# Four units to one store of edge sums, sixteen steps to one store of counts, score products left in PSUM, and one buffer for the positions

**Profile.** One profiled execution on the slowest core, in us unless ns is written; L12 is line 12 of the kernel. 1 busy time (PEld: TensorE's weight loads), 2 busy tenths in 40 slices (PEclk: granted clock), 3 DMA queues, 4 the chain that ended last, 5 costly groups with the idle time before them and its releaser, 6 DMA issues. The chain is left out here.

```text
span 7707.5 us, 52760 instructions
## 1 busy us (share of the span) xinstructions
PE 3404.0 (44%) x13794; PEld 2133.8 (28%) x13796; DVE 4170.3 (54%) x5389; ACT 1512.3 (20%) x3071; POOL 4139.8 (54%) x4239
## 2 busy tenths in 40 slices
PE   4465555553555566564323333323333323333354
PEld 2254444442444454432111111111111111111121
DVE  4566566564656656554434444434445434445588
ACT  0111111111111111100222222222222222222221
POOL 0465555533655655411766665676665576666221
PEclk7666666675766666687555655656555655565577
DMA  0455555534555555353322322222222222233152
GB/s 21 141 159 151 150 156 151 153 90 132 154 151 148 159 154 150 106 198 113 96 81 89 97 92 86 83 85 92 90 91 92 77 88 89 90 94 96 42 194 76
DMA packets 539815, 878.22 MB, mean 114 GB/s; under 512 B 85125, under 2 KB 382577, under 8 KB 531358
## 3 DMA queue, kind: packets, MB, share of 16 engines
q0 software_dynamic: 167968, 479.61, 21.0%
q1 hardware_dynamic: 371576, 395.35, 16.3%
HBM read 553.95 MB, written 320.67 MB: 113 GB/s over the span
## 5 line engine op out<-in xcount | busy, mean ns | idle before, releaser
L1241 POOL DMA_INDIRECT big<-h_tab,big x2352 | 2251.9, 957 | 1142.2 <-issue 837.4
L635 POOL DMA_INDIRECT big<-kv_tab,big x1664 | 1638.4, 985 | 1159.9 <-DVE big L814 703.9
L1281 PE MATMUL psum<-big 128*128 128x512 f32 x1176 | 1051.9, 1048 | 2265.5 <-issue 1152.1
L1307 DVE TENSOR_TENSOR psum<-psum,big 128x1024 f32<-128x1024 f32 x294 | 553.7, 1883 | 1787.7 <-remote 829.8
L1281 PEld LDWEIGHTS psum<-big 128*128 128x128 f32 x1176 | 332.7, 312 | 2822.6 <-issue 1593.1
L1258 ACT COPY big<-big 128x1024 f32<-128x1024 f32 x294 | 568.8, 1935 | 2515.8 <-DVE big L1301 1970.5
L720 PE MATMUL psum<-big 128*128 128x128 bf16 x1408 | 568.2, 404 | 958.9 <-ACT big L674 473.6
L764 PE MATMUL psum<-big 128*128 128x136 f32 x3328 | 778.8, 392 | 184.1 <-DVE big L845 102.6
L674 ACT COPY big<-psum 125x128 f32<-125x128 f32 x1408 | 377.4, 268 | 2124.8 <-remote 1135.5
L764 PEld LDWEIGHTS psum<-big 128*128 128x128 f32 x3328 | 670.5, 282 | 247.1 <-issue 206.2
L809 DVE TENSOR_TENSOR big<-psum,big 128x512 f32<-128x512 f32 x416 | 286.8, 689 | 769.1 <-remote 645.8
(11 more groups left out here) (389 smaller groups left out, 3329.7 us busy)
## 6 DMA issues: line engine op xcount, KB each, us to landing
run_tab<-big SPq DMA_DIRECT2D x294, 512.0 KB
snap_tab<-big SPq DMA_DIRECT2D x176, 448.0 KB
item_tab<-big SPq DMA_DIRECT2D x208, 272.0 KB
big<-loc_tab SPq DMA_DIRECT2D x104, 512.0 KB
big<-h_tab,big POOLq DMA_INDIRECT x2352
big<-kv_tab,big POOLq DMA_INDIRECT x1664
snap_tab<-big SPq DMA_DIRECT2D x176, 52.0 KB
kv_tab<-big SPq DMA_DIRECT2D x10, 640.0 KB
```

What stands on the lines that cost most here:

```text
L635: nc.gpsimd.indirect_dma_start(out=kv[:, b % SLOTS, k, :], out_offset=None, in_=kv_tab, in_offset=bass.IndirectOffsetOnAxis(ap=src_item[:, ...
L1241: nc.gpsimd.indirect_dma_start(out=got[j % RING][:, k * D:(k + 1) * D], out_offset=None, in_=h_tab, in_offset=bass.IndirectOffsetOnAxis(ap ...
L1281: ins_ = nc.tensor.matmul(bank[2 * (j % DEEP) + k][:, :], ea_T[j % DEEP], w_blocks[:, k * 512:(k + 1) * 512], start=True, stop=True)
L1307: nc.vector.tensor_tensor(by_feature(msg[j % DEEP]), by_feature(msg[j % DEEP]), got[j % RING].rearrange("p (t f) -> p f t", f=D), ALU.add) ...
```

**Timings so far.**

| | us |
|---|---|
| median of 3 runs (7667.94 to 7688.51) | 7687.65 |
| the profiled execution's own time | 7709.24 |
| its span | 7707.5 |
| VectorE busy in the span | 4170.3 |
| GpSimd busy in the span | 4139.8 |
| TensorE busy (matmul) in the span | 3404.0 |
| VectorE busy in 250 to 1650 us (1400 us of the first `conv_edges`) | 827.10 |
| VectorE busy in 3700 to 4700 us (1000 us of the first `gine_edges`) | 472.86 |

**Reference program.**

```python
# layer 0, twice: attention over incoming edges
alpha = sum(q[dst] * k[src], -1) * SCALE          # 8 heads of 16
a = exp(alpha - segment_max(alpha, dst)[dst]); a = a / segment_sum(a, dst)[dst]
out = segment_sum(v[src] * a[:, :, None], dst) + x @ sw + sb
# layer 2, three times: messages with edge attributes
m = relu(h[src] + ea) * edge_atten
aggr = segment_sum(m, dst)
```

**Modification.** In `gine_edges` the four row buffers of one unit become two of four units, and one store takes four units (the last one takes two). In `conv_edges` the copies of the counts get 32 places in place of 16, and a store takes 16 of them in place of 8. The room comes from two places: the products of q and k are written over q in its PSUM bank, and `loc_row` has one buffer in place of two, so that its load waits for the one-hots of the load just before it. TensorE may write a q bank again only when the reduction of it is done. `LAST` is the place of the last copy of the counts; in `conv_finish` one of two scratch areas is moved to where `snaps` and what follows it end, and `gine_nodes` reads the last row from where the last store took it.

```diff
+PLACES = 32
-        snaps = take(16 * P)
+        snaps = take(PLACES * P)
...
-                loc_row = [here(4 * PAIR).bitcast(BF) for _ in range(2)]
+                loc_row = here(4 * PAIR).bitcast(BF)
-                prod = [here(512) for _ in range(2)]
...
                             if (t + 11) % 4 == 0 and 0 <= k < 2 * GI:
-                                later(sp, hotT_done, k - 1)
-                                sp.dma_start(loc_row[k % 2], loc_tab[8 * k:8 * (k + 1), :]...).then_inc(loc_in[k % 2], 16)
+                                later(sp, hotT_done, k)
+                                sp.dma_start(loc_row, loc_tab[8 * k:8 * (k + 1), :]...).then_inc(loc_in, 16)
                             for n in counted_at(t - 2):
-                                if n % 8 == 7:
+                                if n % 16 == 15:
                                     sp.wait_ge(snapped, n + 1)
                                     for lo, hi in ((0, 112), (112, 125)):
-                                        sp.dma_start(snap_flat[lo:hi, first_c + n - 7:first_c + n + 1, :], snaps[lo:hi, (n - 7) % 16 * P:(n % 16 + 1) * P]...)
+                                        sp.dma_start(snap_flat[lo:hi, first_c + n - 15:first_c + n + 1, :],
+                                                     snaps[lo:hi, (n - 15) % PLACES * P:(n % PLACES + 1) * P]...)
...
-                            if n % 8 == 0:
-                                later(act, snap_out[n // 8 % 2], 32 * (n // 16))
+                            if n % 16 == 0:
+                                later(act, snap_out[n // 16 % 2], 32 * (n // PLACES))
...
                         def ask(b, i, at):
                             if i == 0:
                                 pe.wait_ge(hotT_done, b // 4 + 1)
-                                later(pe, prod_done, b - 1)
+                                later(pe, alpha_done, b - 1)
...
-                                later(dve, alpha_done, t - 1)
-                                nc.vector.tensor_tensor(prod[t % 2]..., bank[t % 2]..., kv[:, t % SLOTS, :, 0:D], ALU.mult)
+                                nc.vector.tensor_tensor(bank[t % 2]..., bank[t % 2]..., kv[:, t % SLOTS, :, 0:D], ALU.mult)
...
-                                                        prod[t % 2].rearrange(...), AX_X, ALU.add)
+                                                        bank[t % 2][:, :].rearrange(...), AX_X, ALU.add)
...
-        RING, DEEP, ROWS = 6, 3, 4
+        RING, DEEP, LOT = 6, 3, 4
+        LOTS = [(j, min(j + LOT, UNITS)) for j in range(0, UNITS, LOT)]
+        lots_out = [area(29512, LOT * UNIT * D), ring]
...
-                        for j in range(UNITS):
-                            sp.wait_ge(row_done, j + 1)
-                            sp.dma_start(run_rows[:, UNIT * j * D:UNIT * (j + 1) * D], rows_out[j % ROWS]).then_inc(run_out[j % ROWS], 16)
+                        for n, (lo, hi) in enumerate(LOTS):
+                            sp.wait_ge(row_done, hi)
+                            sp.dma_start(run_rows[:, UNIT * lo * D:UNIT * hi * D], lots_out[n % 2][:, 0:(hi - lo) * UNIT * D]).then_inc(run_out[n % 2], 16)
...
-                            later(act, run_out[j % ROWS], 16 * (j // ROWS))
+                            lot = lots_out[j // LOT % 2][:, j % LOT * UNIT * D:(j % LOT + 1) * UNIT * D]
+                            later(act, run_out[j // LOT % 2], 16 * (j // LOT // 2))
```

More of the change, by code:

```diff
@@ L60 @@
 CH2 = CI // 2
+LAST = (CH2 - 1) % 32
+assert CH2 % 16 == 0
 class Chain:
@@ L583, in build @@
         kv_n3 = kv_n.rearrange("p (t d) -> p t d", d=2 * D)
-        q_n = area(B1 + 16384, NT * D)
+        q_n = area(B1 + 16200, NT * D)
         ends = small[:, 0:2 * GI]
@@ L612, in conv_edges @@
                 slot_in = dma_sems(*[f"slot{k}" for k in range(SLOTS)])
-                loc_in = dma_sems("loc_in0", "loc_in1")
+                loc_in, = dma_sems("loc_in")
                 run_out = dma_sems("item_out0", "item_out1")
@@ L652, in _ @@
                             if (t + 11) % 4 == 0 and 0 <= k < 2 * GI:
-                                later(sp, hotT_done, k - 1)
-                                sp.dma_start(loc_row[k % 2], loc_tab[8 * k:8 * (k + 1), :].rearrange("(o i) e -> o (i e)", o=1).to_broadcast([P, 8 * PAIR])).then_inc(loc_in[k % 2], 16)
+                                later(sp, hotT_done, k)
+                                sp.dma_start(loc_row, loc_tab[8 * k:8 * (k + 1), :].rearrange("(o i) e -> o (i e)", o=1).to_broadcast([P, 8 * PAIR])).then_inc(loc_in, 16)
                             for n in counted_at(t - 2):
-                                if n % 8 == 7:
+                                if n % 16 == 15:
                                     sp.wait_ge(snapped, n + 1)
                                     for lo, hi in ((0, 112), (112, 125)):
-                                        sp.dma_start(snap_flat[lo:hi, first_c + n - 7:first_c + n + 1, :], snaps[lo:hi, (n - 7) % 16 * P:(n % 16 + 1) * P].rearrange("p (j l) -> p j l", l=P)).then_inc(snap_out[n // 8 % 2], 16)
+                                        sp.dma_start(snap_flat[lo:hi, first_c + n - 15:first_c + n + 1, :],
+                                                     snaps[lo:hi, (n - 15) % PLACES * P:(n % PLACES + 1) * P].rearrange("p (j l) -> p j l", l=P)).then_inc(snap_out[n // 16 % 2], 16)
                             j = (t - BEHIND - 2) // 2
@@ L665, in _ @@
                             sp.wait_ge(run_out[h], 16 * IT // 8)
-                            sp.wait_ge(snap_out[h], 32 * CH2 // 16)
+                            sp.wait_ge(snap_out[h], 32 * (CH2 // 16 // 2))
                     @block.scalar
@@ L671, in snapshot @@
                             act.wait_ge(mm_c, n + 1)
-                            if n % 8 == 0:
-                                later(act, snap_out[n // 8 % 2], 32 * (n // 16))
-                            nc.scalar.copy(snaps[0:125, n % 16 * P:(n % 16 + 1) * P], bank[7][0:125, 0:P]).then_inc(snapped, 1)
+                            if n % 16 == 0:
+                                later(act, snap_out[n // 16 % 2], 32 * (n // PLACES))
+                            nc.scalar.copy(snaps[0:125, n % PLACES * P:(n % PLACES + 1) * P], bank[7][0:125, 0:P]).then_inc(snapped, 1)
                         for t in range(BATCHES + BEHIND):
@@ L723, in _ @@
                         if layer > 0:
-                            nc.tensor.matmul(bank[7][:, 0:P], ident[:, :], snaps[:, 15 * P:16 * P], start=True, stop=True, skip_group_check=True)
+                            nc.tensor.matmul(bank[7][:, 0:P], ident[:, :], snaps[:, LAST * P:(LAST + 1) * P], start=True, stop=True, skip_group_check=True)
                         pe.wait_ge(q_in, 32)
@@ L790, in one_hots_T @@
                         def one_hots_T(k):
-                            dve.wait_ge(loc_in[k % 2], 16 * (k // 2 + 1))
+                            dve.wait_ge(loc_in, 16 * (k + 1))
                             later(dve, q_done, 4 * k - 4)
-                            nc.vector.tensor_scalar(hot_T[k % 2], loc_row[k % 2], row_p, None, ALU.is_equal).then_inc(hotT_done, 1)
+                            nc.vector.tensor_scalar(hot_T[k % 2], loc_row, row_p, None, ALU.is_equal).then_inc(hotT_done, 1)
                         def count_hots(m):
@@ L807, in _ @@
                                 dve.wait_ge(q_done, t + 1)
-                                later(dve, alpha_done, t - 1)
-                                nc.vector.tensor_tensor(prod[t % 2].rearrange("p (k c) -> p k c", c=D), bank[t % 2][:, :].rearrange("p (k c) -> p k c", c=D),
+                                nc.vector.tensor_tensor(bank[t % 2][:, :].rearrange("p (k c) -> p k c", c=D), bank[t % 2][:, :].rearrange("p (k c) -> p k c", c=D),
                                                         kv[:, t % SLOTS, :, 0:D], ALU.mult).then_inc(prod_done, 1)
@@ L819, in _ @@
                                 nc.vector.tensor_reduce(alpha[t // 8 % 2].rearrange("p (s i h) -> p i s h", s=2, h=HEADS)[:, t % 8 * 2:t % 8 * 2 + 2, :, :],
-                                                        prod[t % 2].rearrange("p (i s h c) -> p i s h c", i=2, s=2, c=CH), AX_X, ALU.add).then_inc(alpha_done, 1)
+                                                        bank[t % 2][:, :].rearrange("p (i s h c) -> p i s h c", i=2, s=2, c=CH), AX_X, ALU.add).then_inc(alpha_done, 1)
                             if 0 <= b < BATCHES:
@@ L865, in conv_finish @@
                 fac = here(6 * HEADS)
-                hots = [area(B1 + 19700 + k * TB * 6 * P, TB * 6 * P).rearrange("p (c n) -> p c n", n=6 * P) for k in range(2)]
+                hots = [area(at, TB * 6 * P).rearrange("p (c n) -> p c n", n=6 * P) for at in (B0, B1 + 19700)]
                 rounds = [(6 * r, min(6 * r + 6, NT)) for r in range(-(-NT // 6))]
@@ L906, in _ @@
                         if layer == 1:
```

(29 more changed lines are left out.)

**After the run.** Run time went up by 6.7%.

The changed kernel takes 8206.8 us in the median (8194.51 to 8211.58, 8 runs), against 7690.04 us for the kernel before in the same comparison (7667.94 to 7702.42, 8 runs). The ratio is 1.0671, 95% interval [1.0658, 1.0684]: 517 us slower.

The account below looks back on a forecast made before the run. Both stages were taken to wait for transfers more than for arithmetic. The sum 7688 - 100 - 50 + 208 = 7746 us gave a forecast of 7745 us, 8 in 10 between 7430 and 8020.

Parts of the forecast that it names:

- the two gains: In `gine_edges` fewer stores of edge sums save 100 us; in `conv_edges` 32 places for counts save 50 us.
- the term for the hold: In `conv_edges` VectorE waits 6 us for the held item store, 104 times, two thirds hidden: 208 us more.

**Why the prediction was wrong.**

The main cause of the measured outcome is one store held behind one load. The change leaves the positions one buffer in place of two, so the load of the next positions can go out only after VectorE has made the one-hots of the last ones, four steps later than where it stands in SyncE's program. SyncE runs its transfers in order and waits there. The next store of item sums behind that load is wanted back by VectorE right after those one-hots, so VectorE waits until it has been issued and has landed, 92 times, 7.8 us each, 717.5 us in the two passes of the attention stage. TensorE, which takes its input from VectorE, is stopped along with it. With that store put ahead of the load, and SyncE still held for three steps, the kernel took 1.0002 of the time before; with it behind, 1.0536; in the changed kernel 1.0671.

1. *That SyncE would be held, and that VectorE would wait for the item store in the step that ends the hold, once in four steps, 104 times.* This was right in the place and nearly in the count: 92 such waits are in the trace, and moving the load four steps down removes them and the loss.

2. *That such a wait lasts 6 us.* Nearly right in the mean: 717.5 / 104 = 6.9 us. Part of that is luck. The transfers were put at 2.6 us from bytes over bandwidth with the item store directly behind the load, and at 6 us with a store of counts between, and 6 us was taken for all, with the fixed latencies named and not sized. The waits measured 6.4 us (58 of them) and 10.2 us (34). A 640 KB store ahead of the gathers landed in 2.9 us. The Trainium skill, page "DMA: Bandwidth & Descriptors", section "Anatomy of one DMA", fits a transfer that GpSimd issues as about 2.0 us plus bytes over 436 GB/s. An estimate from that page for the 784 KB of load and item store would be 3.8 us; here, where SyncE issues them and gathers run beside them, VectorE went on 5.8 us (median) after the store began to be issued, and the measurement decides.

3. *That two thirds of it, 4 of 6 us, would fall into waits that VectorE has anyway, leaving 208 us.* This is the step that failed. The stage grew by 492.3 us at the same busy time, against 717.5 us of new waiting: 225 us or 31% was hidden, not 67%. The waits that were to hide it, 1.7 us a step, were read as the landing of gathers, and they are not. VectorE's product of q and k waits for its gathers and for TensorE's q. In the kernel before, the gathers of each of the 416 products had landed at least 5.9 us before it started (median 17.6), and the last event ahead of all 147 waits called remote was TensorE's q. Such waits did shrink, by 335.6 us (645.8 to 310.2), but the waits ahead of the scan, for TensorE as well, grew by 176.3 us (99.3 + 69.9 to 237.1 + 108.4). Waits for TensorE can hide a stop of VectorE only as far as TensorE works on during it, and it did not get far: its item matmuls waited for VectorE's item one-hots 410.4 us in 104 waits, as many as there are holds, against 11.8 us before. With a hold of three steps and the item store behind the load this was 467.9 us (106 waits), and with the store ahead of the load 15.6 us. So far rows; that TensorE's stop is the whole reason why so little was hidden is a reading of them, and no run changed TensorE's work to test it. That the scan's wait grew was seen, in the kernel with three steps of hold and the store behind too; why it did was not tried. GpSimd's waits for slots grew by 511.5 us (703.9 to 1215.4) at the same busy time; that is the longer stage seen from an engine four steps ahead, and no second cause.

4. *That fewer stores of edge sums would give 100 us.* Wrong: with only that part done the kernel took 1.0025 [1.001, 1.004] of the time before. 1.4 us of a unit in which GpSimd waits for a slot were put down, with an "if", to interference of the stores, and no row showed that; the gathers were written 48 us (median) before the add that uses them. The Trainium skill, page "DMA: Bandwidth & Descriptors", section "Rules for kernel authors", asks for 1 MiB or more in a transfer for the largest bandwidth. These stores went from 512 KB to 2 MB and gained no time, in a stage whose transfer engines were busy for 30% of the time before (3900 to 4700 us).

5. *That 32 places for the counts would give 50 us.* Wrong: with the hold taken away and every other part in place the ratio is 1.0007 [0.9994, 1.002]. ScalarE's remote waits, 1135.5 us before, are still 1024.4 us there. They were taken for waits that more places would end; in the kernel before the last event ahead of all 276 of them was TensorE's count, and a `snap_tab` store ended only 4.3 us of waiting. The counts were not tried alone: against the kernel with only the stores of edge sums changed, the one without the hold took 11 us less (7650.4 to 7639.2), and their intervals overlap.

6. *That the products cost the same over q in PSUM.* Right: that part alone gives 1.0012 [0.9998, 1.0027].

So of the terms behind the forecast of 7745 us the two gains, 150 us, came to nothing that can be told from zero, and the term for the hold was about 5.0 us for each of 104 holds (517 / 104) in place of 2.

**What to carry to other kernels.**

When a buffer is halved, look at the place in the issuing engine's program where the new wait stands, and list the transfers behind it that someone wants back before the wait ends: the cost lies in those, not in the buffer. Moving the load two or four steps down, closer to where its buffer is free, cost nothing here and removed the 6.7%. Before a new stop is netted against waits that an engine has anyway, look at what those waits are for, and whether the engine that ends them works on during the stop. Here it was TensorE, and it was stopped along. A wait that the profile calls remote has no named releaser: list what the instruction waits for in the code, and compare the times of each.

**What the runs showed of the hardware.**

A store of 272 KB issued right behind a load of 512 KB on SyncE's queue let its reader go on 5.8 us (median of 58) after its issue began, against 2.9 us for a store of 640 KB with no gathers beside it. Issuing the two stores of 16 counts kept SyncE for 3.6 us in the median (1.8 to 6.4), where the two of 8 counts took 0.9 us before. TensorE's event for q came 3.9 us (median) after the end that the profile models for its last matmul, ahead of the 147 waits of the product that are called remote in the kernel before; what keeps it that long was not traced. Writing sums of edges with 16 KB in a row to each partition in place of 4 KB changed the whole kernel's time by 0.25%.
